# Causal score maxima in one row each, and expert slot tiles numbered in three parts

### What does this kernel compute?

```python
scores = einsum("bhqd,bhkd->bhqk", qf, kf) * scale      # qf, kf after rope
weights = softmax(where(k > q, -inf, scores))
x = layernorm(x + einsum("bhqk,bhkd->bhqd", weights, v))
w, idx = top_k(softmax(x @ gate_w.T), 2)
y = sum over e of swiglu(x, w1[e], w3[e], w2[e]) * (w of the tokens that chose e)
x = layernorm(x + y + swiglu(x, sw1, sw3, sw2))
```

### Which lines change?

The maxima of the own chunk: a bank now holds whole causal rows (tile 3 with 512 keys; tiles 2 and 0 with 384 and 128; tile 1 with 256), and the mask goes over the last 128 columns of each tile only. Slot tiles: the tiles that the first three chunks fill to the last row (`FULL`) are numbered first, then those that they begin (`PSTART`, `PEND`), then those that the last chunk adds. At least `SURE` = 9 tiles are of the first kind, and their loads wait for the early scatters only. The expert of each tile is found in three parts, behind items 2, 4 and 10.

```diff
-SHARED_BANKS = ((1, 3), (2,))
+OWN_BANKS = ((3,), (2, 0), (1,))
...
+    SURE = -(-(TOP_K * EARLY * P - EXPERTS * (P - 1)) // P)
...
-        if n == 0:
-
-            return [(i, i * P, P, i * P) for i in range(TPC)]
-
-        starts = np.cumsum([0] + [i * P for i in SHARED_BANKS[n - 1]])
-        return [(i, 0, i * P, int(at)) for i, at in zip(SHARED_BANKS[n - 1], starts)]
+        ends = np.cumsum([(i + 1) * P for i in OWN_BANKS[n]])
+        return [(i, 0, (i + 1) * P, int(end) - (i + 1) * P) for i, end in zip(OWN_BANKS[n], ends)]
...
-            sp.wait_ge(scattered, 16 * TOP_K * TT)
+            sp.wait_ge(scattered[0], 16 * TOP_K * EARLY)
...
+            for j in range(SURE):
+                load(j, j % RING, j)
+            sp.wait_ge(scattered[1], 16 * TOP_K * TPC)
+            turns = (SLOTS - SURE) // UNROLL
...
-                if masked:
-                    ins = nc.tensor.matmul(dst.rearrange("p (i k) -> p i k", i=TPC), ident_b[:],
-                                           mask_b[:].unsqueeze(1).to_broadcast([P, TPC, P]), start=False, stop=True,
+                if own:
+                    first, last = parts[0][2] - P, parts[-1][3] + parts[-1][2]
+                    ins = nc.tensor.matmul(dst[:, first:last].rearrange("p (i k) -> p i k", k=P), ident_b[:],
+                                           mask_b[:].unsqueeze(1).to_broadcast([P, (last - first) // P, P]), start=False, stop=True,
...
-            nc.vector.memset(mx[:], NEG).then_inc(mx_cleared, 1)
...
-                if kb == c and i == 0:
-                    nc.vector.tensor_reduce(mx[:, u % 2, h * TPC:(h + 1) * TPC, c:c + 1],
-                                            bank_of(bank).rearrange("p (i k) -> p i k", i=TPC), AX.X, ALU.max)\
...
+            def move_on(at, n):
+                link(nc.vector.tensor_tensor(grid[:, at], place[:, at], along_t(row_of(CAP), n), ALU.is_ge))
+                link(nc.vector.scalar_tensor_tensor(out=grid[:, at], in0=grid[:, at], scalar=float(P),
+                                                    in1=along_t(row_of(JUMP), n), op0=ALU.mult, op1=ALU.mult))
+                link(nc.vector.tensor_tensor(place[:, at], place[:, at], along_t(row_of(AHEAD), n), ALU.add))
+                link(nc.vector.tensor_tensor(place[:, at], place[:, at], grid[:, at], ALU.add))
...
             def early_slots():
                 wait_read(dve, ("ranks", 0, 0))
-                count_tiles(tiles[:, TILES0, :], tiles[:, N0, :])
-                tiles_before(tiles[:, START0, :], tiles[:, TILES0, :])
-                link(nc.vector.tensor_scalar(tiles[:, AHEAD, :], tiles[:, START0, :], float(P), None, ALU.mult))
-                link(nc.vector.tensor_tensor(place[:, 0:EARLY], place[:, 0:EARLY], along_t(tiles[:, AHEAD, :], EARLY), ALU.add))
+                count_tiles(row_of(TILES0), row_of(N0))
+                link(nc.vector.tensor_scalar(row_of(N1), row_of(N0), float(1 - P), None, ALU.add))
+                count_tiles(row_of(FULL), row_of(N1))
+                tiles_before(row_of(FSTART), row_of(FULL))
+                link(nc.vector.tensor_tensor(row_of(FEND), row_of(FSTART), row_of(FULL), ALU.add))
+                link(nc.vector.tensor_tensor(row_of(MORE), row_of(TILES0), row_of(FULL), ALU.subtract))
+                tiles_before(row_of(PSTART), row_of(MORE))
+                link(nc.vector.tensor_scalar(row_of(PSTART), row_of(PSTART), tiles[:, FEND, EXPERTS - 1:EXPERTS], None, ALU.add))
+                link(nc.vector.tensor_tensor(row_of(PEND), row_of(PSTART), row_of(MORE), ALU.add))
+                link(nc.vector.tensor_scalar(row_of(CAP), row_of(FULL), float(P), None, ALU.mult))
+                link(nc.vector.tensor_scalar(row_of(AHEAD), row_of(FSTART), float(P), None, ALU.mult))
+                link(nc.vector.tensor_tensor(row_of(JUMP), row_of(PSTART), row_of(FEND), ALU.subtract))
+                move_on(slice(0, EARLY), EARLY)
                 write_slots(0)
...
+            def experts_of_full():
+                tiles_ended(0, FEND)
+                zero_behind(0)
+            def experts_of_partial():
+                tiles_ended(1, PEND)
+                zero_behind(1)
+                link(nc.vector.tensor_tensor(expert_f[:, 0, :], expert_f[:, 0, :], expert_f[:, 1, :], ALU.add))
+            def experts_of_late():
+                tiles_ended(1, END1)
...
                 if n == 2:
                     low_last_rows()
+                    experts_of_full()
...
                 if n == 4:
                     last_softmax()
+                    experts_of_partial()
...
-                if n == 8:
-                    experts_of()
+                if n == 10:
+                    experts_of_late()
```

More of the change, by code:

```diff
@@ L272, in build_program @@
         ones_b = lay("ones_b", early, 13016, [P, P], BF16)
-        tiles = lay("tiles", early, 13080, [P, 12, EXPERTS])
+        tiles = lay("tiles", early, 13080, [P, 14, EXPERTS])
         blank = lay("blank", early, 0, [P, RING, ROW])
@@ L1534, in second_choice @@
                   .then_inc(members_ready, 1)
-            N0, TILES0, START0, END0, CAP, AHEAD, N1, MORE, START1, JUMP, END1 = range(11)
+            N0, TILES0, FULL, FSTART, FEND, PSTART, PEND, CAP, AHEAD, JUMP, N1, MORE, START1, END1 = range(14)
             def count_tiles(to, count):
@@ L1572, in room_left @@
[L1572 to L1574 removed]
+                link(nc.vector.scalar_tensor_tensor(out=row_of(N1), in0=row_of(FULL), scalar=float(-P),
+                                                    in1=row_of(N0), op0=ALU.mult, op1=ALU.add))
@@ L1576, in late_tiles @@
+                link(nc.vector.scalar_tensor_tensor(out=row_of(CAP), in0=row_of(TILES0), scalar=float(P),
+                                                    in1=row_of(N0), op0=ALU.mult, op1=ALU.subtract))
+                link(nc.vector.tensor_scalar(row_of(AHEAD), row_of(PSTART), float(P), None, ALU.mult))
+                link(nc.vector.tensor_tensor(row_of(AHEAD), row_of(AHEAD), row_of(N1), ALU.add))
             def late_tiles():
@@ L1587, in late_tiles @@
                 link(nc.vector.tensor_tensor(tiles[:, END1, :], tiles[:, START1, :], tiles[:, MORE, :], ALU.add))
             def late_slots():
-                last = slice(EARLY, TT)
-                link(nc.vector.tensor_tensor(grid[:, last], place[:, last], along_t(tiles[:, CAP, :], TPC), ALU.is_ge))
-                link(nc.vector.scalar_tensor_tensor(out=grid[:, last], in0=grid[:, last], scalar=float(P),
-                                                    in1=along_t(tiles[:, JUMP, :], TPC), op0=ALU.mult, op1=ALU.mult))
@@ L1595, in late_slots @@
-                link(nc.vector.tensor_tensor(place[:, last], place[:, last], along_t(tiles[:, AHEAD, :], TPC), ALU.add))
-                link(nc.vector.tensor_tensor(place[:, last], place[:, last], grid[:, last], ALU.add))
-                write_slots(1)
-            def experts_of():
-                for n, end in enumerate((END0, END1)):
-                    link(nc.vector.tensor_tensor(grid2[:], tiles[:, end:end + 1, :].to_broadcast([P, 48, EXPERTS]),
-                                                 iota_slot.unsqueeze(2).to_broadcast([P, 48, EXPERTS]), ALU.is_le))
-                    link(nc.vector.tensor_reduce(expert_f[:, n, :], grid2[:], AX.X, ALU.add))
-                link(nc.vector.scalar_tensor_tensor(out=expert_f[:, 0, :], in0=expert_f[:, 0, :], scalar=float(EXPERTS),
-                                                    in1=expert_f[:, 0, :], op0=ALU.not_equal, op1=ALU.mult))
+                move_on(slice(EARLY, TT), TPC)
```

48 lines of the change are left out of this document (27 added, 21 removed).

### What did one profiled run look like?

How to read it: one execution, slowest core, us unless ns; L and a number is a source line. 1 busy time by engine, 2 the same in 40 slices (tenths; PEclk the granted TensorE clock), 3 DMA queues, 4 the chain that set the end, 5 groups by cost and what they waited for, 6 DMA issues and landing times.

```text
span 789.3 us, 13246 instructions
## 1 busy us (share of the span) xinstructions
PE 705.3 (89%) x4150; PEld 468.9 (59%) x4151; DVE 561.8 (71%) x1279; ACT 395.3 (50%) x848; POOL 242.8 (31%) x297
## 2 busy tenths in 40 slices
PE   3589899899999999999999999999999799999910
PEld 3577575565766566556645565554477677777700
DVE  6666679978879977786798888753676655555545
ACT  2225465556656566666665777656823222222204
POOL 6426173440081207011511000010166513333332
PEclk9759799999999999999999999999999999999965
DMA  4854215043015101500421274522342133333254
GB/s 138 214 161 112 79 42 147 27 129 90 1 44 146 55 1 42 121 1 1 121 61 64 64 242 161 153 69 56 89 115 98 61 87 103 107 107 107 87 186 159
DMA packets 45096, 75.94 MB, mean 96 GB/s; under 512 B 5695, under 2 KB 23359, under 8 KB 44863
## 3 DMA queue, kind: packets, MB, share of 16 engines
q1 hardware_dynamic: 37423, 57.55, 26.9%
q0 software_dynamic: 4896, 13.67, 5.0%
q10 hardware_dynamic: 2720, 4.00, 1.4%
HBM read 41.91 MB, written 32.93 MB: 95 GB/s over the span
## 4 chain that ended last, share of the span: by engine, by line
PE 71%; DVE 15%; issue 4%; DMA 4%; ACT 3%; ACTq 1%; POOL 1%; SPq 0%; POOLq 0%; DVEq 0%
PE banks_ps L1079 16%; PE banks_ps L1136 15%; PE banks_ps L1116 14%; PE banks_ps L1173 7%; DVE mx L1343 5%; PE banks_ps L1207 5%; PE banks_ps L994 3%; PE banks_ps L1084 2%; PE banks_ps L1186 2%; ACT probs L881 2%; PE banks_ps L1269 1%; PE banks_ps L1195 1%; DVE base L1777 1%; PE banks_ps L1220 1%; DMA q_stack<-m_rows 1%
## 5 line engine op out<-in xcount | busy, mean ns | idle before, releaser
L881 ACT ACTIVATE probs<-banks_ps 128x512 f32<-128x512 f32 (+3 forms) x640 | 302.4, 546 | 185.5 <-PE banks_ps L1116 169.2
L1343 DVE TENSOR_REDUCE mx<-banks_ps 128x1 f32<-128x512 f32 (+3 forms) x576 | 307.6, 593 | 66.1 <-PE banks_ps L1079 65.2
L1079 PE MATMUL banks_ps<-k_stack,q_stack 96*128 96x512 f32 (+3 forms) x832 | 249.8, 364 | 7.1 <-DMA q_stack<-kq_split 3.1
L1116 PE MATMUL banks_ps<-q_stack,k_stack 98*128 98x512 f32 (+3 forms) x640 | 242.1, 397 | 12.1 <-ACT probs L881 6.6
L1079 PEld LDWEIGHTS banks_ps<-k_stack,q_stack 96*128 96x128 f32 x832 | 150.9, 200 | 84.7 <-DVE mx L1343 36.4
L1116 PEld LDWEIGHTS banks_ps<-q_stack,k_stack 98*128 98x128 f32 x640 | 121.9, 194 | 50.5 <-ACT probs L881 28.2
L735 POOL TENSOR_SCALAR_AFFINE_SELECT probs<-probs 128x512 f32<-128x512 f32 x64 | 40.9, 639 | 333.7 <-ACT probs L881 333.5
L1136 PE MATMUL banks_ps<-probs,v_ones 128*17 128x512 f32 (+3 forms) x1280 | 133.9, 536 | 0.9 <-POOL probs L735 0.9
L791 POOL DMA_INDIRECT token_y<-ys,dest x47 | 45.6, 970 | 82.0 <-DVE ys L1753 79.2
L1136 PEld LDWEIGHTS banks_ps<-probs,v_ones 128*17 128x17 f32 x1280 | 29.5, 97 | 65.3 <-issue 38.5
L1337 DVE TENSOR_REDUCE mx<-banks_ps 128x4 f32<-128x512 f32 x64 | 44.2, 691 | 28.7 <-PE banks_ps L1084 27.2
(11 more groups left out here) (180 smaller groups left out, 690.1 us busy)
## 6 DMA issues: line engine op xcount, KB each, us to landing
kq_split<-kq_stage SPq DMA_DIRECT2D x32, 256.0 KB, 3.4
k_stack<-kq_split SPq DMA_DIRECT2D x8, 768.0 KB, 6.7
q_stack<-kq_split SPq DMA_DIRECT2D x32, 192.0 KB, 5.7
xg<-slot_x SPq DMA_DIRECT2D x47, 130.0 KB, 2.2
slot_x<-blank SPq DMA_DIRECT2D x11, 520.0 KB, 6.3
w_up_sb<-w_up SPq DMA_DIRECT2D x16, 352.0 KB
kq_split<-kq_stage SPq DMA_DIRECT2D x32, 128.0 KB, 3.3
x_raw<-xT SPq DMA_DIRECT2D x4, 512.0 KB, 5.5
```

Of the source, the lines that this page charges most:

```text
L881: nc.scalar.activation(probs[:, s % PROB_BUFS, h, off:CH], score_bank(n)[:, off:CH], ACT.Exp)\
L1079: ins = nc.tensor.matmul(dst[:, at:at + keys], q_stack[0:STACK, u % 4, h, tile * P:(tile + 1) * P], k_stack[0:STACK, pair, kb * CH + k0:kb ...
L1116: nc.tensor.matmul(score_bank(n)[:, off:CH], k_stack[:, 2 * g + h // 2, b * P:(b + 1) * P], q_stack[:, u % 4, h, off:CH], start=True, stop ...
L1343: last = nc.vector.tensor_reduce(mx[:, u % 2, h * TPC + tile, column:column + 1], bank_of(bank)[:, at:at + keys], AX.X, ALU.max)
```

### How long did it take before?

| what | us |
|---|---|
| median of three runs | 795.77 (789.0 to 796.28) |
| the profiled execution, its own time | 791.07 |
| its span, first to last instruction | 789.3 |
| TensorE busy in the span | 705.3 (89%) |
| VectorE, ScalarE, GpSimd busy | 561.8, 395.3, 242.8 |

### Faster or slower?

The kernel now needs 0.77% less time.

The changed kernel takes 789.15 us (median of 14 runs, 785.17 to 794.22), the kernel before 794.77 in the same session (789.0 to 798.29); the ratio is 0.9923 with a 95% interval of 0.9900 to 0.9945, so 6 us less (4.4 to 8). Forecast were 790.0 and 5.8 less. In a later session (e8) it came to 0.9954 (0.9929 to 0.9979). Two runs of the kernel before (804.54 and 804.6 us) and one of e2 (801.59) lay over 1.5% above the fastest of their kernel and stand in no ratio. The profiled execution took 787.88 us, with a span of 786.1 and a mean granted clock of 0.951, the same as in the one before.

The account below looks back on a forecast made before the run. PE was taken to bound attention, and PE and VectorE in turn the shared expert. Terms -6.3 + 4.1 + 1.0 + 0.2 - 4.8 = -5.8 us against the median 795.77 gave 790.0 us, range 781 to 801.5.

Parts of the forecast that it names:

- the likeliest case: Whole kernel: the forecast itself, 790.0 us, its own range 787 to 794, chance 0.48.
- Own banks on PE, 0.10 saved a head: Attention, own-chunk maxima on PE: a head costs 0.94 us in place of 1.04; 4.8 us for 48 heads.
- The rival of exposed weight loads: Two 128-column masks a head cost 0.20 us each; a head loses 0.08, whole 801.4 us, slower; chance 0.13.
- First chunk, 1.5: Attention's first 16 heads, 8 at half clock: two thirds of the saving counted because of DMA waits, 1.5 us gained.
- Attention in all, 6.3: All of attention: 6.3 us gained from the new banks, bounds 14.1 gained to 5.1 lost.
- theory B of e1: Attention, maxima alone: saved PE time is given back inside attention, slots carry the gain; 2 us or less, ratio 0.9975 or above.
- `early_slots`, +4.1: End of attention: 14 added chained VectorE operations, 4.5 us, make the shared expert's items 4.1 us later.
- Clock behind the new wait, +1.0: Shared expert's start: PE runs at low clock behind its longer wait, 1.6 us on PE, 1.0 us lost.
- The rival in which the clock stays low for ten us: Behind the shared expert's new wait: 3.8 us lost in place of 1.0, whole 792.8 us; chance 0.10.
- First two parts of the experts, +0.2: Shared expert, behind items 2 and 4: first part fits VectorE's silu wait, second sticks out by 0.2 us.
- The stall behind item 8, -4.8: Shared expert, ninth item: PE's 3.37 us stall and the slow stretch behind it go, 4.8 us gained.
- Early loads, contained in the -4.8: First slot tile: waiting for early scatters alone removes the next wait; no own gain; without it about 4 us lost.

Follow-up runs that it names:

- e8: The changed kernel, unchanged, measured again in a later session: 790.74 us, ratio 0.9954 to the kernel before the change.
- e2: The changed kernel with the old banks of maxima, so the slot part alone: ratio 1.0010 to the kernel before the change.
- e1: The kernel before the change with the new banks, masks and reduces of maxima alone, nothing of the slots: ratio 0.9930 to the kernel before.
- e3: The changed kernel, but the first loads of slot tiles wait for the late scatters too: ratio 0.9996 to the kernel before the change.
- e4: The changed kernel with the second and third part of the experts both behind item 8: ratio 1.0013 to the kernel before the change.
- e7: The kernel before the change with the new banks and `experts_of` cut in two, no tiles numbered first, loads late: ratio 0.9932 to the kernel before.
- e6: The changed kernel with the ranks and `early_slots` one loop step earlier: ratio 0.9929 to the kernel before the change.
- e5: The changed kernel with ranks and `early_slots` one loop step earlier and the three row-word copies moved ahead: ratio 0.9902 to the kernel before the change.

### Why the prediction held in sum and missed in parts

The forecast of 790.0 and the likeliest case were right. No part came out with the opposite sign, but two came out at about nothing. Step by step:

- *Own banks on PE, 0.10 saved a head.* The prices of matmuls held; a head costs 0.025 more than the sum that was made, 0.015 of it in the three masks, which cost about 0.12 each. Heads in after stand 1.67 us apart with their scores, in before 1.74 to 1.75, so 0.07 to 0.08 is saved. For 48 heads that is 3.4 to 3.8 where 4.8 was counted. The rival of exposed weight loads is out: it wanted 0.20 a mask where 0.12 is found.
- The Trainium skill (TensorE: Matmul & The Clock Gate, section Back-to-back issue gap) gave 0.04 a head as an estimate, from its price of 81 ns for 128 columns; the starts in this trace say 0.07 to 0.08, which lies between that and the 0.10 from the rows.
- *First chunk, 1.5.* In the profiled pair this gave nothing: the same `values` matmul starts at 95.04 in both. At half clock heads stand 1.79 apart in after and 1.95 in before (masks from 37.6 us on), so 0.16 is saved where 0.19 was counted, and PE's busy time in the first 95 us fell from 68.88 to 66.17; waiting took its place. The prediction had named the waits for DMA there and still counted two thirds. One pair doesn't settle it: in the nine other profiled executions with the new banks that matmul starts between 93.15 and 95.87, in e2, with the old ones, at 97.30. What the first chunk gives stays open.
- *Attention in all, 6.3.* e1 measures 5.6 (3.4 to 7.7). Each run lists its mean granted clock; a straight line with one slope through the 188 runs that list one and stand in a ratio (6.0 us for each 0.01 of clock) leaves 4.8 us, with 0.9 either way, to e1 at equal clock. That is an adjustment and not a measurement, since a kernel's own waits move its clock. The heads' 3.4 to 3.8 lie at the lower end of the first range and just under the second. A stretch of some 35 heads in which the clock is full shows less still; its ends are these `values` matmuls, two rows of the timeline of before and two of after:

```profile
162.96 1.91 PE L1136 MATMUL banks_ps<-probs,v_ones 128*17 128x512 f32 x16
516.57 1.91 PE L1136 MATMUL banks_ps<-probs,v_ones 128*17 128x512 f32 x16
...
164.48 1.91 PE L1144 MATMUL banks_ps<-probs,v_ones 128*17 128x512 f32 x16
516.57 1.91 PE L1144 MATMUL banks_ps<-probs,v_ones 128*17 128x512 f32 x16
```

After gains 1.5 us there; between the same matmuls e3, with the same banks, gains 2.2 (164.16 to 515.57), and e2, with the old banks, loses 0.1 (166.19 to 519.87). That is 0.04 to 0.06 a head, so a part of the 0.07 to 0.08 is given back inside attention, the first half of theory B of e1. Where the rest of the 4.8 to 5.6 comes from stays open.

- *`early_slots`, +4.1.* Against the shared expert's start the first `down_shared` came 3.7 us later and the items behind it 3.9. The wait at the first `down_shared` was forecast at 4.8 and was 4.36.
- *Clock behind the new wait, +1.0.* The clock fell as forecast, for some 3.4 us; but the matmuls that it slowed lay beside VectorE's norm of the last rows, for which PE had waited 1.22 us in before. So the shift was hardly larger behind them: 3.8 us at TensorE's transposes of the last rows (584.60 in after, 582.79 in before). The term put 1.0 of 1.6 us on the path, and 0.1 to 0.2 of it was there. In e3 the clock was low from 575.3 to 582.2, and the items behind came 0.4 later than in after. The rival in which the clock stays low for ten us is out for these executions.
- *First two parts of the experts, +0.2.* About 0: VectorE's waits for silu were room enough. The waits for silu at `wide_hide` fell from three and 5.5 us to two and 2.4.
- *The stall behind item 8, -4.8* (its pieces, 3.4, 1.6 and 0.3, make 4.7). Measured -5.1 in after, from the `down_shared` at 619.78 (617.87 in before) to the first slot up, and e4 puts back 5.4.
- *Early loads, contained in the -4.8.* Right in place, but the text held the case without them for 4 us less; e3 shows 5.1, since PE's wait for rows drags the clock down.

Two terms that were too large had opposite signs: attention (by 0.7 against e1, by more against the heads) and the clock (by 0.8); smaller misses had too. That they nearly cancel is luck: the sum is better than its parts. And the profiled pair alone would have misled: its 3.2 us in the span contain 2.0 in front of the shared expert, where falls of the clock that belong to neither kernel weigh as much as the change.

### What carries over to other kernels?

Before work is added to a chain so that a later transfer may leave early, find out what the chain stands in front of: here 14 small operations on VectorE, one behind the other, cost PE 3.9 us at one end of a stage so that loads could leave early at the other, and e7, without them, took the same time to the end. Moving the same chain one step earlier, into a wait that VectorE already had, won 3.0 us behind attention and lost 1.0 in it (e6, by the marks of one profiled execution). A stage's gain is best read as the time between two of its own marks (here the first `up_shared` and the end), because it repeated to 0.2 us in two pairs of executions, where whole executions differ by 9. Where one short idle time of TensorE can cost a slow stretch behind it, count a wait twice: once as idle time, once for the clock, if TensorE bounds what comes next. It did in e3 and e4; behind the new wait in after it did not, and the slow stretch cost next to nothing.

### What the chip showed that was not expected

The same idle time of PE has the clock fall in one execution and not in the next, in one and the same program. In e8 PE waits at the place where after waits 0.95 us; this is its row in the timeline of e8:

```profile
149.03 0.74 PE L1006 MATMUL banks_ps<-latent,w_split 128*128 128x256 f32 x4 [0.96 <-DVE mx L1342]
```

In after the four matmuls behind that wait take 1.22 and the clock is at 0.50 of full speed, 1.2 GHz, until 155.8; in e8 they take 0.74 and the clock is granted in full there. It falls 20 us later instead, from a window of e8:

```profile
170.00:172.00 2.00, 2.00 (x13) 0.46 (x6) 0.00 (x0) 0.00 (x0) 0.23 (x1) 0.50 0.52 116
```

What decides can't be read from these traces. Falls of this kind put the first `up_shared` anywhere from 567.13 (e3) to 572.04 (e4) in kernels with equal attention: up to there the clock was low for 41 us in e3 and for 51 us in e4. With them goes most of the spread of 4 to 11 us between runs of one kernel: mean clocks run from 0.936 to 0.958 in the 188 runs, at about 6 us for each 0.01.

At the waits of the shared expert and the first slot tile the length went with the answer: behind 1.08 and 1.37 us at the first `down_shared` (e5, e6) the matmuls ran at the higher level, behind 2.38 (e7), 2.45 (e3), 3.37 (before), 3.59 (e4) and 4.36 (after) at the lower one.
